# Attention scores from pairs of heads stacked by way of DRAM, with the keys projected ahead of the queries

### Which function is being tuned?

```python
x = x + tanh(g_xattn) * xattn(layernorm(x), ctx, ctx)     # x 32 x 100 x 256, ctx 32 x 361 x 256
x = x + tanh(g_ffn) * ffn(layernorm(x))
# xattn: 16 heads of 16
q = (layernorm(Q) * g + b) @ Wq.T ; k = (layernorm(K) * g + b) @ Wk.T ; v = V @ Wv.T
L = clip((q @ k.T) / 16, -10000, 10000)                   # per head, 100 x 361
O = layernorm(softmax(L) @ v)
O = O + gelu(O @ Wo.T)
# ffn: router over 16 experts, top 2, capacity 500, plus a shared expert
```

### What was edited?

A pair of heads is stacked in the 128 rows of one matmul: 32 rows of high keys, 32 of low keys, 32 of high keys again, and 32 rows of ones; against them high, high and low queries and the rows of minus the maximum. The 32 rows are two heads of 16, and the queries of the pair stand twice, with the other head's rows zero. One matmul then gives all terms of a head pair: a score unit has four matmuls of 200 columns (128 rows) in place of four of 400; a max product has 96 rows and includes the low parts. To get from 128 partitions of a projection to four groups of 32 rows, three times over, the parts are written to DRAM and read back: per batch one write and three reads for the keys and the same for the queries. The high and low parts come from one instruction each rather than two of 64 partitions. In the step, the keys (K0, K1) are projected, rounded and stacked ahead of the queries. The masked fills of GpSimd per batch are smaller, its fills at the start larger. The two lead chunks run together in the last step rather than one in each of the last two.

```diff
-    PER = [("zT", 2), ("nT0", 2), ("nT1", 2), ("OT", -1), ("mT1", 0), ("Q", 2), ("K0", 2),
-           ("K1", 2), ("V0", 2), ("V12", 2), ("mT0", 1), ("oT", -1), ("OP", -1)]
+    PER = [("zT", 2), ("nT0", 2), ("nT1", 2), ("OT", -1), ("mT1", 0), ("K0", 2),
+           ("K1", 2), ("Q", 2), ("V0", 2), ("V12", 2), ("mT0", 1), ("oT", -1), ("OP", -1)]
...
+        qd = pair("q_of_pairs", [128, 2, KH, 2, LQ], BF16)
+        k2 = pair("k_hi_and_lo", [128, 2, KH, LK], BF16)
+        q_rows = [nc.dram_tensor(f"q_of_pairs_rows{s}", (128, 2 * KH * 2 * LQ), BF16, kind="Internal").ap()
+                  for s in range(2)]
+        k_rows = [nc.dram_tensor(f"k_rows{s}", (128, 2 * KH * LK), BF16, kind="Internal").ap() for s in range(2)]
+        kt = several(3, "k_stacked", [128, HP, LK], BF16)
+        qt = several(3, "q_stacked", [128, HP, 2, LQ], BF16)
...
+        HIGH, ALL, MAX = slice(0, 64), slice(0, 96), slice(96, 128)
+        def slots(k):
+            return slice(k, HP, 2)
+        def copies(n):
+            return 16 * 3 * n
...
-                def copy_k(b):
-                    s = b % 3
-                    sp.wait_ge(kh_done, 4 * b + 4)
+                def keep_q(b):
+                    s = b % 2
+                    sp.wait_ge(qd_done, 2 * b + 2)
+                    sp.dma_start(q_rows[s], qd[s][:, :, :, :, :].rearrange("p l k i q -> p (l k i q)")
+                                 ).then_inc(q_kept[s], 16)
+                def keep_k(b):
+                    s = b % 2
+                    wait_emptied(sp, "K1", b)
+                    sp.dma_start(k_rows[s], k2[s][:, :, :, :].rearrange("p l k t -> p (l k t)")
+                                 ).then_inc(k_kept[s], 16)
+                def stack_q(b):
+                    s, w = b % 2, b % 3
+                    sp.wait_ge(q_kept[s], 16 * (b // 2 + 1))
+                    if b > 2:
+                        sp.wait_ge(scores_done, 6 * (b - 2))
+                    src = q_rows[s].rearrange("(g p) (l c) -> l p g c", g=4, l=2)
                     for c in range(2):
-                        sp.dma_start(k1[s][own(c), :, :].rearrange("p (k c) t -> p c k t", c=2)[:, c, :, :],
-                                     ks[s][own(c), :, :].rearrange("p (k c) t -> p c k t", c=2)[:, c, :, :]
-                                     ).then_inc(k1_copied[s], 16)
-                sp.wait_ge(k1_ones, 3)
-                for b in range(B):
-                    if has(b + 2):
-                        sp.wait_ge(norm_done, b + 1)
-                        load_ctx(sp, ins, m, b + 2, b % 2)
-                    elif b == B - 2:
+                        sp.dma_start(qt[w][32 * c:32 * c + 32, :, :, :].rearrange("p (g k) i q -> p g (k i q)", k=KH),
+                                     src[0]).then_inc(qt_loaded[w], 16)
+                    sp.dma_start(qt[w][64:96, :, :, :].rearrange("p (g k) i q -> p g (k i q)", k=KH),
+                                 src[1]).then_inc(qt_loaded[w], 16)
+                def stack_k(b):
+                    s, w = b % 2, b % 3
+                    sp.wait_ge(k_kept[s], 16 * (b // 2 + 1))
+                    src = k_rows[s].rearrange("(g p) (l c) -> l p g c", g=4, l=2)
+                    for c in range(3):
+                        sp.dma_start(kt[w][32 * c:32 * c + 32, :, :].rearrange("p (g k) t -> p g (k t)", k=KH),
+                                     src[c % 2]).then_inc(kt_loaded[w], 16)
+                sp.wait_ge(kt_ones, 3)
+                sp.wait_ge(qt_cleared, 3)
+                for t in range(-2, B):
+                    if has(t + 4):
+                        sp.wait_ge(norm_done, t + 3)
+                        load_ctx(sp, ins, m, t + 4, t % 2)
+                    if has(t + 2):
+                        keep_k(t + 2)
+                        stack_k(t + 2)
+                        keep_q(t + 2)
+                        stack_q(t + 2)
+                    if t % 2 == 0 and has(t):
+                        zero_rows(t // 2)
+                    if t == B - 2:
                         wg, wu, wd = m.shared_w
                         load_gate_up(sp, (wg, wu, wd), ins["sw_gate"], ins["sw_up"], m.shared_loaded)
                         load_down(sp, (wg, wu, wd), ins["sw_down"], m.shared_loaded)
-                    copy_k(b)
-                    if b % 2 == 0:
-                        zero_rows(b // 2)
                 sp.wait_ge(xg_zeroed, 16 * E)
...
-                def q_blocks_high(b):
-                    pool.wait_ge(qh_twice, b + 1)
-                    for k in range(KH):
-                        last = nc.gpsimd.tensor_tensor(
-                            qbh[b % 3][:, k, :, :].rearrange("p (c h) q -> p c h q", c=2),
-                            qd[:, k, :, :].unsqueeze(2).to_broadcast([128, 2, 4, LQ]),
-                            m.pairmask_b[:, :].rearrange("p (c h) -> p c h", c=2).unsqueeze(3)
-                            .to_broadcast([128, 2, 4, LQ]), ALU.mult)
-                    last.then_inc(qb_done, 1)
-                def q_blocks_low(b):
+                def q_pairs(b):
+                    s = b % 2
                     wait_emptied(pool, "Q", b)
-                    for k in range(KH):
-                        last = nc.gpsimd.tensor_tensor(
-                            qbl[b % 3][:, k, :, :], ql[:, k, :].unsqueeze(1).to_broadcast([128, HH, LQ]),
-                            m.headmask_b[:, :].unsqueeze(2).to_broadcast([128, HH, LQ]), ALU.mult)
-                    last.then_inc(qb_done, 1)
+                    if b > 1:
+                        pool.wait_ge(q_kept[s], 16 * (b // 2))
+                    for l, src in enumerate((qh, ql)):
+                        nc.gpsimd.tensor_tensor(
+                            qd[s][:, l, :, :, :], src[:, :, :].unsqueeze(2).to_broadcast([128, KH, 2, LQ]),
+                            m.first_or_second[:, :].unsqueeze(1).unsqueeze(3).to_broadcast([128, KH, 2, LQ]),
+                            ALU.mult).then_inc(qd_done, 1)
                 def max_rows(b, k):
                     wait_emptied(pool, f"mT{k}", b)
-                    for c in range(2):
-                        other = own(1 - c)
-                        nc.gpsimd.tensor_tensor(
-                            qbl[b % 3][other, k, 4 * c:4 * c + 4, :],
-                            mT[other, :].unsqueeze(1).to_broadcast([64, 4, LQ]),
-                            m.half_b[other, :].unsqueeze(2).to_broadcast([64, 4, LQ]),
-                            ALU.mult).then_inc(mrow_done, 1)
-                        pool.wait_ge(mrow_done, 4 * b + 2 * k + c + 1)
+                    nc.gpsimd.tensor_tensor(
+                        qt[b % 3][MAX, slots(k), :, :], mT[MAX, :].unsqueeze(1).to_broadcast([32, HH, LQ])
+                        .rearrange("p (g i) q -> p g i q", i=2),
+                        m.quarter_b[MAX, :].rearrange("p (g i) -> p g i", i=2).unsqueeze(3)
+                        .to_broadcast([32, 4, 2, LQ]), ALU.mult).then_inc(mrow_done, 1)
+                    pool.wait_ge(mrow_done, 2 * b + k + 1)
...
                     if has(t - 1):
                         o_rstd(t - 1)
-                    if has(t + 2):
-                        q_blocks_high(t + 2)
                     if has(t + 3):
                         rstd_and_shift(t + 3)
+                    if t == B:
+                        lead_rstd(nc, pool, m, 0)
                     if has(t - 1):
                         o_gain(t - 1)
                     if has(t + 2):
-                        q_blocks_low(t + 2)
+                        q_pairs(t + 2)
...
-                    nc.gpsimd.memset(k1[s][:, :, :], 1.0).then_inc(k1_ones, 1)
+                    nc.gpsimd.memset(qt[s][:, :, :, :], 0.0).then_inc(qt_cleared, 1)
+                    nc.gpsimd.memset(kt[s][:, :, :], 1.0).then_inc(kt_ones, 1)
...
                 def q_low(b):
-                    bank = bank_of("Q", b)
                     wait_filled(dve, "Q", b)
                     dve.wait_ge(qh_done, b + 1)
-                    for c in range(2):
-                        last = nc.vector.tensor_tensor(
-                            ql[own(c), :, :], bank[own(c), 0:KH * LQ].rearrange("p (k q) -> p k q", k=KH),
-                            qd[own(c), :, c, :], ALU.subtract)
-                    last.then_inc(emptied_by("Q", b), 1)
+                    nc.vector.tensor_tensor(ql[:, :, :], bank_of("Q", b)[:, 0:KH * LQ]
+                                            .rearrange("p (k q) -> p k q", k=KH), qh[:, :, :], ALU.subtract
+                                            ).then_inc(emptied_by("Q", b), 1)
...
                     if h == 0:
-                        pe.wait_ge(qb_done, 2 * b + (2 if clips else 1))
-                    if j == 0:
-                        wait_emptied(pe, f"K{k}", b)
+                        pe.wait_ge(qt_loaded[b % 3], copies(b // 3 + 1))
+                        pe.wait_ge(kt_loaded[b % 3], copies(b // 3 + 1))
                     if 8 * b + h // 2:
```

(131 more changed lines are left out.)

43 lines of the change are left out of this document (13 added, 30 removed).

### What did one profiled run look like?

The page is one execution under the profiler, slowest core; times in us unless marked ns, Lnnn a source line. Parts: engine busy times, 40 slices in busy tenths (PEclk is TensorE's granted clock), DMA queues, the critical chain, the costliest instruction groups (busy, mean ns, idle before and its releaser), DMA issues. The chain is left out here.

```text
span 1101.2 us, 21140 instructions
## 1 busy us (share of the span) xinstructions
PE 1021.4 (93%) x7428; PEld 684.6 (62%) x7428; DVE 674.9 (61%) x1988; ACT 581.6 (53%) x1096; POOL 719.6 (65%) x999
## 2 busy tenths in 40 slices
PE   2699999999999999999999874999999999999994
PEld 1467777777776777777776643566555655665662
DVE  4578787878778787878878755788822211221221
ACT  0567677777767777776767654766502111111110
POOL 2568788787878788787878743365642556556555
PEclk8899999999999999999999996899999999999998
DMA  6211112021111102121111002131122444665622
GB/s 192 60 55 35 48 44 57 22 62 40 43 39 47 54 23 61 41 51 32 47 54 54 28 2 81 30 84 54 38 78 80 111 91 115 137 118 111 135 60 21
DMA packets 73183, 69.71 MB, mean 63 GB/s; under 512 B 29416, under 2 KB 64128, under 8 KB 73082
## 3 DMA queue, kind: packets, MB, share of 16 engines
q1 hardware_dynamic: 40928, 59.73, 19.5%
q0 software_dynamic: 30720, 7.92, 5.3%
q10 hardware_dynamic: 1434, 0.75, 0.3%
HBM read 43.02 MB, written 26.33 MB: 63 GB/s over the span
## 5 line engine op out<-in xcount | busy, mean ns | idle before, releaser
L671 DVE TENSOR_REDUCE score_max<-max_ring 100x1 f32<-100x361 f32 x512 | 264.2, 527 | 113.8 <-PE max_ring L1016 107.3
L831 ACT ACTIVATE probs<-scores 121x800 f32<-121x800 f32 x189 | 158.2, 837 | 49.7 <-PE scores L1045 48.3
L515 POOL TENSOR_TENSOR q_block_lo<-minus_max_T,half_rows_bf 64x400 bf16<-64x400 bf16 x128 | 109.6, 856 | 95.2 <-ACT minus_max_T L869 87.9
L1016 PE MATMUL max_ring<-k_hi_and_lo,q_block_hi 128*100 128x361 bf16 x512 | 164.6, 326 | 3.0 <-DVE score_max L671 2.7
L1713 POOL DMA_INDIRECT out<-y,output_row x64 | 126.7, 1980 | 26.1 <-issue 26.1
L1797 ACT ACTIVATE expert_silu<-gate_psum 128x500 f32<-128x500 f32 (+1 forms) x48 | 28.1, 585 | 209.9 <-PE up_psum L1750 209.9
L1041 PE MATMUL scores<-q_block_hi,k_hi_and_lo 128*121 128x400 bf16 x378 | 130.5, 345 | 0.0
L1827 DVE TENSOR_TENSOR hidden<-expert_silu,up_psum 128x500 f32<-128x500 f32 (+1 forms) x48 | 32.4, 674 | 154.7 <-ACT expert_silu L1797 154.7
L1045 PE MATMUL scores<-q_block_lo,k_hi_and_ones 128*121 128x400 bf16 x378 | 125.7, 333 | 0.0
L496 POOL TENSOR_TENSOR q_block_hi<-q_hi_twice,pairmask_bf 128x800 bf16<-128x800 bf16 x64 | 95.9, 1519 | 26.8 <-ACT q_hi_twice L816 26.8
L1077 PE MATMUL sum_bank<-probs,v 120*32 120x100 f32 (+1 forms) x3072 | 105.7, 255 | 5.6 <-ACT probs L831 5.3
(11 more groups left out here) (212 smaller groups left out, 1937.0 us busy)
## 6 DMA issues: line engine op xcount, KB each, us to landing
ctx_raw<-in_ctx SPq DMA_DIRECT2D x32, 360.0 KB
expert_rows_weighted<-zeros SPq DMA_DIRECT2D x16, 503.9 KB
rows<-expert_rows_weighted SPq DMA_DIRECT2D x16, 503.9 KB
k_hi_and_ones<-k_hi_and_lo SPq DMA_DIRECT2D x64, 90.2 KB, 2.3
expert_gate<-in_w_gate SPq DMA_DIRECT2D x16, 352.0 KB, 5.9
expert_up<-in_w_up SPq DMA_DIRECT2D x16, 352.0 KB, 8.1
expert_down<-in_w_down SPq DMA_DIRECT2D x16, 256.0 KB, 2.8
x<-in_x SPq DMA_DIRECT2D x8, 400.0 KB
```

Of the source, the lines that this page charges most:

```text
L515: nc.gpsimd.tensor_tensor(qbl[b % 3][other, k, 4 * c:4 * c + 4, :], mT[other, :].unsqueeze(1).to_broadcast([64, 4, LQ]), m.half_b[other, : ...
L671: nc.vector.reduce_max(mx[b % 2][:, h ^ 4:(h ^ 4) + 1], mring[h % 2][0:LQ, 0:LK], axis=X).then_inc(max_emptied[h % 2], 1)
L831: nc.scalar.activation(probs[u % 2][0:KN[u % KT], :, :].rearrange("p (c h) q -> p c (h q)", c=2), score_banks(b, u)[0:KN[u % KT], :, 0:4 * ...
L1016: nc.tensor.matmul(bank, qbh[b % 3][:, k, j, :], keys, start=not clips, stop=True).then_inc(max_filled[h % 2], 1)
```

### How fast was the old version?

| | |
|---|---|
| median of 3 executions | 1110.61 us (1105.65 to 1110.7) |
| profiled execution: time, span | 1102.89 us, 1101.2 us |
| granted TensorE clock, mean | 0.974 |
| busy over the span | PE 93%, POOL 65%, DVE 61%, ACT 53% |
| busy from 100 to 400 us | PE 300.0, POOL 242.3, DVE 239.5, ACT 222.5 us of 300 |
| mean DMA share there | 0.17 |
| granted clock there | 1.00 |
| length of a step | 18.8 us (85 row maxima from 300 to 400 us, 16 a step) |

### Faster or slower?

Slower: a run takes 5.5% more time than it did.

The kernel takes 1173.53 us (median of 4, 1161.3 to 1180.85) against 1109.13 us before (median of 4): ratio 1.0548, 95% interval 1.0456 to 1.0641, slower. (The slowest execution counts as disturbed and is not in the ratio.) The profiled execution's span went from 1101.2 to 1159.6 us, by 58.4 us.

What follows compares the result with a forecast made beforehand. The prediction took a 19.1 us loop of queries going by DRAM to bound each attention step. It summed 1111 + 9 (steps) + 8 (start) = 1128 us, and said 1124 for contention and shorter landings, range 1065 to 1155.

Steps and rivals of the forecast that it cites:

- What the smaller products save: Attention steps, TensorE: score matmuls of 200 columns start 0.085 us apart, saving 2.0 us a step, 62 us over 31 steps.
- What limits the step: Attention steps: the next batch's queries, going by DRAM, form the limiting loop; TensorE's saving becomes a wait for them.
- The length of the loop: Max product to next step's: 11.4 us to VectorE's low part, 13.1 after GpSimd, 15.6 after the write, 19.1 after reads.
- The step before: Attention steps of the old kernel: 18.8 us each, so the loop is 0.3 us longer and 31 steps cost 9 us.
- The start: Ahead of the first normalisation: GpSimd's fill grows from 3 x 1,444 to 3 x 4,488 elements, by an estimated 8 us.
- The end: The moved lead chunks were counted as nothing.
- The strongest contrary case: Attention steps: write and reads take about 4 us together, queries land in time, TensorE sets 16.8 us steps; kernel about 1057 us.

### Why was the prediction right in its direction and wrong in its size?

The main cause: after the change a step of attention cannot open before the queries projected in the step before have been rounded, masked by GpSimd, written to DRAM and read back three times. That loop takes 20.5 us a step, against 19.1 us for the whole step before and 17.2 us that the work itself needs now. With the max products taking the queries of the batch before, and all transfers kept, the wait was gone and the kernel took 1063.7 us, against 1173.5 with the change and 1109 without it; the maxima of that run are those of other queries, so it measures the wait and does not replace the kernel. Between the profiled executions before and after, the loop makes 40.1 us of the 58.4 us, and a later start of attention 17.1.

- What the smaller products save. Forecast: 2.0 us a step, 62 us in all. The run without the wait took 17.21 us a step in place of 19.1 and 62.1 us less from the first to the last max product, and the narrower products start 0.086 us apart at the median (forecast 0.085). Right, and all of it lost again.
- What limits the step. Forecast: the loop of the queries by way of DRAM, which turns the saving into a wait. Right: TensorE's idle time ahead of the max products rose from 3.0 us to 82.4, of which 80.9 until queries landed.
- The length of the loop: the step that failed. Forecast: 19.1 us, counted term by term at the pace of the trace before: 11.4 us from the step's first max product until VectorE has the queries' low part, 1.7 for GpSimd's products, 2.5 for the write, 3.5 for the reads. Measured: 20.5 us in the mean of 28 steps: 12.0, then 2.1, 0.2 until the write is issued, 3.0 and 3.2. Two things were put at nothing.
  - The clock. The wait was taken to cost its own length only, but TensorE's clock falls around most of the waits. Where it fell to 0.50, VectorE had the low part about 12.1 us after that product; in the three steps where it stayed at 1.00, 10.6 us after it. With ten products of 361 columns, of no use, filling the wait, the clock was 0.99 in place of 0.92 and the loop 19.7 us: so keeping the clock up is worth about 0.8 us of a step, 24 us from the first to the last max product (626.6 us against 651.0).
  - What else the engines and the queue have to do. Even with the clock up the loop is 0.6 us longer than forecast: its first term is shorter (10.7 us), but GpSimd takes 2.1, the write is issued 0.2 later and takes 3.2, and the reads take 3.5. In the step that opens at 307.95 us after the change, GpSimd is still at the output rows when the low part is ready at 320.00 us, and begins at 320.48. The write is issued while the reads of the keys are under way; in a run with the queries projected and stacked ahead of the keys again, which took 1164.3 us in all, it landed in 1.9 us at the median. That fits a write held up by those reads, though no run took them away by themselves.
- The step before was put at 18.8 us, by counting row maxima in a window of 100 us; the roundings of queries lie 19.1 us apart. That went the other way: measured against 19.1, the forecast loop would have cost nothing.
- The start. Forecast: 8 us for GpSimd's larger fills. The first max product came 17.1 us later. The traces show two parts: GpSimd's first power of the variance starts at 34.83 us in place of 27.95, and from there to the first max product it takes 22.9 us in place of 12.7, with the first queries too going by DRAM. The fills were sized well (6.9 us later), and the first trip through the loop was left out. The order has little to do with it: in the run with the queries ahead of the keys the first max product still came at 55.7 us. No run took this part by itself.
- The end. The moved lead chunks were put at nothing; what follows the last max product takes 1.2 us more.
- The strongest contrary case (the queries land in time, a step of 16.8 us, 1057 us) is close to what was measured once the max products were given queries of a step earlier: 17.2 us and 1063.7 us.

The start of attention in the trace after the change (timeline):

```profile
29.38 2.50 POOL L607 MEMSET k_stacked<- 128x2888 bf16 x1
...
34.83 1.05 POOL L517 TENSOR_TENSOR rstd<-var_eps,minus_half 128x4 f32<-128x4 f32 x1
...
49.13 0.85 POOL L534 TENSOR_TENSOR q_of_pairs<-q_lo,first_or_second 128x400 bf16<-128x400 bf16 x1
...
51.02 0.43 SPq L452 DMA_DIRECT2D q_of_pairs_rows<-q_of_pairs  x1
54.65 0.78 SPq L468 DMA_DIRECT2D q_stacked<-q_of_pairs_rows  x2
...
57.72 0.54 PE L1018 MATMUL max_ring<-k_stacked,q_stacked 96*100 96x361 bf16 x1 [8.45 <-DMA q_stacked<-q_of_pairs_rows]
```

The fills end late, the first queries are masked by 49.98 us, and two transfers in a row then hold the first max product until 57.72 us; TensorE is idle for the 8.45 us ahead of it.

### What carries over to other kernels?

When a transfer is put between a projection in one step and the first instruction of the next, add up the whole way round, from that instruction to itself: if it is longer than the busiest engine's step, the saving is lost however idle the other engines are. Give the operand another step of slack before making anything cheaper: the run that did without the wait, with queries of the batch before, was 110 us faster, and no run here made the right queries a step earlier. And a wait of TensorE is not priced by its length alone: look at the granted clock behind it.

### What had not been expected of the hardware

A wait of 2.33 us for data was followed by 2.3 us at a granted clock of 0.50, with a mixed stretch on either side (0.71 and 0.94), though TensorE had been busy for all of the time from 100 to 400 us but these waits (267.9 us busy, 32.1 us of waits). The length does not tell which waits do it: one of 1.68 us had a fall beside it, one of 2.55 us had none.

Two transfers in a row, 200 KB to DRAM and 3 x 100 KB back, took 5.8 us from the first issue to the product that waited, while the 16 DMA engines were busy for 0.72 of the time of the write and 0.55 of that of the reads. So not all of it is a fixed cost: the same write took 3.0 us at the median behind the reads of the keys and 1.9 us with the queries first. The Trainium skill, "DMA: Bandwidth & Descriptors", section "Anatomy of one DMA — SWDGE (gpsimd) path", gives a fixed cost of about 2.0 us for each transfer, whatever its size, and puts most of it down to the confirmed write; it says so of another issuing path. The medians here for transfers issued by SyncE, 2.2 us for a read of 100 KB and 1.9 to 3.0 us for the write of 200 KB, are of that order.
